# Attention steps laid out anew, with V and output products in three f32r passes

**Profile.** The page is one execution under the profiler, slowest core; times in us unless marked ns, Lnnn a source line. Parts: engine busy times, 40 slices in busy tenths (PEclk is TensorE's granted clock), DMA queues, the critical chain, the costliest instruction groups (busy, mean ns, idle before and its releaser), DMA issues. The chain is left out here.

```text
span 1346.6 us, 20047 instructions
## 1 busy us (share of the span) xinstructions
PE 1267.9 (94%) x6880; PEld 1096.1 (81%) x6880; DVE 690.3 (51%) x1600; ACT 627.3 (47%) x1215; POOL 555.8 (41%) x354
## 2 busy tenths in 40 slices
PE   4999999999999998999999999988899999799996
PEld 4878888888888887888888888877687888688885
DVE  4444444454544464354545454545445656754545
ACT  2544545445554555565555545433535524334231
POOL 2664557456547455466635643211340220202210
PEclk9999999999999999999999999999899999899999
DMA  2331201111112111121111101000000000001000
GB/s 90 83 110 25 55 21 44 28 48 44 28 42 49 28 28 39 25 55 40 24 28 48 44 24 40 5 17 1 16 2 16 16 1 16 9 9 48 9 9 31
DMA packets 41138, 43.66 MB, mean 32 GB/s; under 512 B 12616, under 2 KB 35656, under 8 KB 40784
## 3 DMA queue, kind: packets, MB, share of 16 engines
q1 hardware_dynamic: 40752, 42.32, 12.3%
q10 hardware_dynamic: 288, 0.07, 0.0%
HBM read 20.36 MB, written 2.10 MB: 17 GB/s over the span
## 5 line engine op out<-in xcount | busy, mean ns | idle before, releaser
L776 DVE CUSTOM_DVE_ANT_0 ring<-ring,hidden 128x128 f32<-128x128 f32 (+7 forms) x256 | 195.1, 764 | 287.2 <-PE ring L498 286.5
L529 PE MATMUL mix<-exps_turned,v_sb 128*128 128x256 f32 (+1 forms) x1280 | 303.4, 360 | 0.0
L498 PE MATMUL ring<-kT,qT 128*128 128x512 f32 (+3 forms) x1152 | 265.3, 361 | 16.0 <-ACT exps L650 15.0
L529 PEld LDWEIGHTS mix<-exps_turned,v_sb 128*128 128x128 f32 x1280 | 229.8, 190 | 26.0
L650 ACT ACTIVATE exps<-ring,neg_max 128x128 f32<-128x128 f32 (+7 forms) x256 | 189.4, 740 | 118.6 <-DVE neg_max L776 114.3
L659 ACT ACTIVATE exps_turned<-turned 128x512 f32<-128x512 f32 (+1 forms) x160 | 88.8, 555 | 281.7 <-PE turned L512 281.6
L498 PEld LDWEIGHTS ring<-kT,qT 128*128 128x128 f32 x1152 | 185.3, 190 | 39.3 <-ACT exps L650 16.9
L798 DVE SCALAR_TENSOR_TENSOR y_sb<-ring,inv_sum,y_sb 128x256 f32<-128x256 f32 x256 | 112.1, 480 | 135.3 <-PE ring L540 135.3
L868 POOL TENSOR_TENSOR cos_part<-taken,cos_sb 128x1024 f32<-128x1024 f32 x38 | 89.8, 2362 | 215.4 <-ACT taken L623 215.4
L512 PE MATMUL turned<-ident,exps 128*128 128x128 f32 x1152 | 178.6, 273 | 0.0
L512 PEld LDWEIGHTS turned<-ident,exps 128*128 128x128 f32 x1152 | 143.3, 142 | 21.6 <-issue 0.2
(11 more groups left out here) (181 smaller groups left out, 1711.3 us busy)
## 6 DMA issues: line engine op xcount, KB each, us to landing
rotated<-taken SPq DMA_DIRECT2D x76, 256.0 KB, 3.7
raw_q<-in_L_attn_Wq_dram SPq DMA_DIRECT2D x32, 128.0 KB, 3.4
raw_o<-in_L_attn_Wo_dram SPq DMA_DIRECT2D x32, 128.0 KB, 3.6
y_sb<-in_L_attn_x_dram SPq DMA_DIRECT2D x2, 1024.0 KB, 7.9
exps_and_mu<-in_L_ffn_mu_dram SPq DMA_DIRECT2D x1, 2048.0 KB, 9.4
ffn_w_sb<-in_L_ffn_W_dram SPq DMA_DIRECT2D x16, 128.0 KB, 2.5
ffn_w_sb<-in_L_ffn_W_dram SPq DMA_DIRECT2D x8, 256.0 KB
out_dram<-y_sb SPq DMA_DIRECT2D x4, 512.0 KB, 3.4
```

The costliest lines, as they stand in the source:

```text
L498: last = nc.tensor.matmul(ring_cols(item, lo, hi - lo), qT[:, H % QUERIES, a, i * P:(i + 1) * P], kT[:, G % 2, m, lo:hi], start=k == 0, st ...
L529: last = nc.tensor.matmul(out, v_sb[:, G % 2, j * P:(j + 1) * P], exps_turned[:, n % HELD, cols], start=j == 0, stop=alone)
L776: nc.vector.tensor_tensor_reduce(tile, tile, hidden[:, N - width:N], -1.0, 3.0e38, ALU.add, ALU.min, neg_max[:, H % 2, i:i + 1]).then_inc( ...
```

**Starting point.**

| | before |
|---|---|
| time, median of 3 runs | 1348.91 us (1347.94 to 1350.91) |
| the profiled execution | 1348.43 us, span 1346.6 us |
| TensorE matmuls (PE) busy | 1267.9 us, 94% |
| TensorE weight loads (PEld) busy | 1096.1 us, 81% |
| VectorE (DVE) busy | 690.3 us, 51% |
| ScalarE (ACT) busy | 627.3 us, 47% |
| GpSimd (POOL) busy | 555.8 us, 41% |
| mean granted TensorE clock | 0.987 |

**Reference program.**

```
q = (x @ Wq).reshape(b, n, 16, 128).transpose(0, 2, 1, 3)
k = (x @ Wk).reshape(b, n, 4, 128).transpose(0, 2, 1, 3)
v = (x @ Wv).reshape(b, n, 4, 128).transpose(0, 2, 1, 3)
q, k = apply_rotary(q, cos, sin), apply_rotary(k, cos, sin)
k, v = jnp.repeat(k, 4, axis=1), jnp.repeat(v, 4, axis=1)
scores = einsum('bhid,bhjd->bhij', q, k) / sqrt(128)
attn = softmax(where(causal, scores, min), axis=-1)
out = einsum('bhij,bhjd->bhid', attn, v) * head_scale
x = layernorm(x + out.transpose(0, 2, 1, 3).reshape(b, n, 2048) @ Wo)
x = layernorm(x + soft_moe_ffn(x))     # 16 experts of 128 slots
```

**Modification.** Off the diagonal (p < w), the turned exps are split into a high part (ScalarE) and a low part (VectorE, from the PSUM bank and the high part), V is split likewise once for each key group, and the V product is three f32r passes. Tiles on the diagonal stay plain f32. The output product is also three f32r passes: mixed is split by ScalarE and VectorE, Wo by GpSimd. The items of the ten steps are placed anew, so that each step uses the ring for at most one item of two banks or two of one bank; outputs come in pairs. Score tiles 4 to 7 are made as two halves of equal width (tile 4 as 320 and 320 columns, not 512 and 128). SBUF for it comes from single buffers of raw and split weights: k and v share one, and q has one.

```diff
@@ -59,10 +59,11 @@
     def weigh(H, w, p):
         plan.append(("weigh", H, w, p))
         if p == w:
-            deferred.extend([("invert", H, w), ("mixed_copy", H, w)])
-
-    def output(H, w):
-        plan.extend([("output", H, w), ("add_output", H, w)])
+            deferred.extend([("invert", H, w), ("mixed_hi", H, w), ("mixed_lo", H, w)])
+
+    def output(H, *ws):
+        plan.extend([("output", H, w) for w in ws])
+        plan.extend([("add_output", H, w) for w in ws])
 
     def turn_x(b, c):
...
@@ -143,52 +144,63 @@
         following, ahead = H + 1 < total, H + 2 < total
         G, place = H // share, H % share
         group_ahead = G + 1 < sequences * groups
-        if n == (0 if H else 4):
-            if H + 3 < total:
-                weights("q", H + 3)
-            if group_ahead and place in (0, 1):
-                weights("kv"[place], G + 1)
+        if n == (0 if H else 4) and group_ahead:
+            if place == 0:
+                weights("k", G + 1)
+            if place == 2:
+                weights("v", G + 1)
+        if n == 2 and H + 3 < total:
+            weights("q", H + 3)
         if n == 4 and following:
             out_weights(H + 1)
         if H == 0 and n == 2 and sequences > 1:
             plan.append(("load_x", 1))
-        plan.extend([("turn_exps", H, w, p), ("copy_a" if step % 2 == 0 else "copy_b", H, w, p)])
-        settle()
-        if n in (0, 2):
-            top(H, 6 + n // 2)
-        if H == 0 and n == 1:
-            split_rope("q", 1)
-        if n == 1 and ahead:
-            rope("q", H + 2)
+        plan.append(("turn_exps", H, w, p))
+        if p == w:
+            plan.append(("copy_b" if w % 2 else "copy_a", H, w, p))
+        else:
+            plan.extend([("exps_hi", H, w, p), ("exps_lo", H, w, p)])
+        if step >= 2:
+            weigh(*flow[step - 2])
+        if n != 1:
+            settle()
+        if n == 0:
+            top(H, 6)
+        if n == 1:
+            if H == 0:
+                split_rope("q", 1)
+            if ahead:
+                rope("q", H + 2)
+            settle()
+        if n == 2 and H:
+            output(H - 1, 2, 3)
+        if n == 3:
+            top(H, 7)
         if following:
-            for i in {4: (0, 1), 5: (2,), 6: (3,), 7: (4,), 8: (5,)}.get(n, ()):
+            for i in {4: (2, 3), 5: (0, 1), 7: (4,), 8: (5,)}.get(n, ()):
                 top(H + 1, i)
-        if n == 5 and group_ahead:
+        if n == 6:
+            output(H, 0, 1)
+        if n == 9 and group_ahead:
             if place == 1:
                 rope("k", G + 1)
             if place == 2:
                 plan.append(("project", "v", G + 1))
                 deferred.append(("take", "v", G + 1))
-        if n == 9 and group_ahead and place == 2:
-            plan.extend([("turn_v", G + 1), ("v_copy", G + 1)])
+            if place == 3:
+                plan.extend([("turn_v", G + 1), ("v_copy", G + 1), ("v_hi", G + 1), ("v_lo", G + 1)])
         if n == 7 and ahead:
             split_rope("q", H + 2)
-        if n == 1 and group_ahead and place == 2:
+        if n == 6 and group_ahead and place == 2:
             split_rope("k", G + 1)
-        if H == 1 and n in (7, 9) and sequences > 1:
-            turn_x(1, (n - 7) // 2)
-        if step >= 2:
-            weigh(*flow[step - 2])
-        if n == 3 and H:
-            output(H - 1, 3)
-        if n in (4, 6, 9):
-            output(H, {4: 0, 6: 1, 9: 2}[n])
+        if H in (0, 12) and n == 9 and sequences > 1:
+            turn_x(1, H // 12)
         early(H, n)
     weigh(*flow[-2])
     weigh(*flow[-1])
     settle()
     settle()
-    output(total - 1, 3)
+    output(total - 1, 2, 3)
...
-    HELD = 3
+    HELD = 2
+    diagonals = [tile for tile in flow if tile[1] == tile[2]]
+    inner = [tile for tile in flow if tile[1] != tile[2]]
+    slot_at = {tile: n for tiles in (diagonals, inner) for n, tile in enumerate(tiles)}
     windows = [item[1:] for item in plan if item[0] == "output"]
     window_at = {window: n for n, window in enumerate(windows)}
-    takes = [item[1:] for item in plan if item[0] == "take"]
+    takes = [item[1:] for item in plan if item[0] == "take" and item[1] != "v"]
     ropes = [item[1:] for item in plan if item[0] == "rope_add"]
...
+        raw_q = sb("raw_q", [P, KT, DH])
         raw_o = sb("raw_o", [P, D])
-        wk_sb = sb("wk_sb", [P, 2, KT, DH], F32R)
-        wv_sb = sb("wv_sb", [P, 2, KT, DH], F32R)
-        wq_sb = sb("wq_sb", [P, 2, 2, KT, DH], F32R)
-        wo_sb = sb("wo_sb", [P, 2, D])
+        wkv_sb = sb("wkv_sb", [P, 2, KT, DH], F32R)
+        wq_sb = sb("wq_sb", [P, 2, KT, DH], F32R)
+        wo_sb = sb("wo_sb", [P, 2, 2, D], F32R)
         hidden = sb("hidden", [P, N])
...
+
+        def turned_by(H, w, p):
+
+            return ("copy_b" if w % 2 else "copy_a") if p == w else "exps_lo"
 
...
                         pe.wait_ge(done["rope_lo"], count("rope_lo", "q", H))
                         if G:
                             pe.wait_ge(done["rope_lo"], count("rope_lo", "k", G))
                     free_ring(item)
                     width = (i + 1) * P
-                    for lo in range(0, width, BANK):
-                        hi = min(width, lo + BANK)
+                    piece = width if i < 4 else width // 2
+                    for half in range(width // piece):
                         for k, (a, m) in enumerate(PARTS):
-                            last = nc.tensor.matmul(ring_cols(item, lo, hi - lo), qT[:, H % QUERIES, a, i * P:(i + 1) * P],
-                                                    kT[:, G % 2, m, lo:hi], start=k == 0, stop=k == 2)
+                            last = nc.tensor.matmul(ring_cols(item, half * BANK, piece), qT[:, H % QUERIES, a, i * P:(i + 1) * P],
+                                                    kT[:, G % 2, m, half * piece:(half + 1) * piece], start=k == 0, stop=k == 2)
                     last.then_inc(done[kind], 1)
                 if kind == "turn_exps":
...
                     H, w, p = which
                     n, G, window = flow_at[tuple(which)], H // SHARE, window_at[H, w]
-                    pe.wait_ge(done["copy_b" if n % 2 else "copy_a"], n // 2 + 1)
+                    pe.wait_ge(done[turned_by(H, w, p)], count(turned_by(H, w, p), H, w, p))
                     if p == 0:
                         if window >= 2:
-                            pe.wait_ge(done["mixed_copy"], window - 1)
+                            pe.wait_ge(done["mixed_lo"], window - 1)
                         if w == 0:
                             pe.wait_ge(done["v_copy"], count("v_copy", G))
+                            pe.wait_ge(done["v_lo"], count("v_lo", G))
                     for half in range(2):
                         j = 2 * p + half
                         alone = p == w and half == 1
                         out = mix[:, window % 2, P:PAIR] if alone else mix[:, window % 2, 0:PAIR]
                         cols = slice(PAIR, 3 * P) if alone else slice(half * PAIR, (half + 1) * PAIR)
-                        last = nc.tensor.matmul(out, v_sb[:, G % 2, j * P:(j + 1) * P], exps_turned[:, n % HELD, cols],
-                                                start=j == 0, stop=alone)
+                        if p == w:
+                            last = nc.tensor.matmul(out, v_sb[:, G % 2, j * P:(j + 1) * P], exps_turned[:, slot_at[H, w, p] % 2, cols],
+                                                    start=j == 0, stop=alone)
+                        else:
+                            for k, (a, m) in enumerate(PARTS):
+                                last = nc.tensor.matmul(out, v_parts[:, G % 2, a, j * P:(j + 1) * P],
+                                                        exp_parts[:, slot_at[H, w, p] % HELD, m, cols], start=j == 0 and k == 0, stop=False)
                     last.then_inc(done[kind], 1)
                 if kind == "output":
 
                     H, w = which
                     window = window_at[H, w]
-                    pe.wait_ge(done["mixed_copy"], window + 1)
-                    pe.wait_ge(done["scale_out"], count("scale_out", H))
+                    pe.wait_ge(done["mixed_lo"], window + 1)
+                    pe.wait_ge(done["out_lo"], count("out_lo", H))
                     free_ring(item)
                     for t in range(2):
-                        last = nc.tensor.matmul(ring_cols(item, t * D, D), mixed[:, window % 2, t * P:(t + 1) * P], wo_sb[:, H % 2, :],
-                                                start=True, stop=True)
+                        for k, (a, m) in enumerate(PARTS):
+                            last = nc.tensor.matmul(ring_cols(item, t * D, D), mixed[:, window % 2, a, t * P:(t + 1) * P], wo_sb[:, H % 2, m, :],
+                                                    start=k == 0, stop=k == 2)
                     last.then_inc(done[kind], 1)
 
...
```

(135 more changed lines are left out.)

16 lines of the change are left out of this document (7 added, 9 removed).

**Forecast.** TensorE was taken to bound the attention stage: 1348.9 - 33 (f32r passes) - 3 (tile 4) - 6 (exp waits) + 3 (new waits and start) = 1310 us, with a range of 1284 to 1340 us.

**After the run.** Change in run time: -3.7%.

The changed kernel takes 1300.22 us (median of 4 runs, 1296.22 to 1302.27) against 1349.91 us before (1347.94 to 1351.96): a ratio of 0.9628, 95% interval 0.9600 to 0.9656, or 49.7 us less. The profiled execution of it took 1299.83 us.

A forecast was written before the change was run, and what follows sets the result against it.

The forecast's parts named there:

- TensorE bounds the stage, so the sum is one of its time: Attention stage, about 60 to 895 us: matmuls busy 736.9 of 750 us, VectorE 372 us, ScalarE 394 us.
- 640 products a launch, 52 ns less each, 33 us: Inner V and output products: three f32r passes take 384 ns against 436 ns in plain f32, saving 33 us.
- The low parts and the longer chain cost about 2 us: ScalarE then VectorE read every inner tile, plus mixed's low part: few new waits, 2 us in all.
- The layout takes 6 us of waits away, tile 4 gives 3 us: Regular ring use removes about 6 of 11.8 us waiting for exps; score tile 4 as two 320-column pieces saves 3 us.
- The start loses about 1 us by single weight buffers: At the kernel's start, single weight buffers were expected to cost about 1 us.
- The FFN stage stays as it was: The FFN stage, after attention, was expected to be unchanged.
- Slower by a wait of over 1 us in each head for the serial chain: VectorE's queue of high part, low part, row maximum makes TensorE wait; time near 1360 us; chance of slower 0.14.

**Why the prediction was right, and which steps missed.**

The main cause of the faster time is the f32r passes: they cut the V and output products from 362.8 to 317.9 us of TensorE's time. TensorE was the bound before and after. Their worth in the end time is less, 30.9 us: with all products in plain f32 in the new layout the kernel took 1331.1 us, with the passes 1300.2 us. The other 19.5 us come from the rest of the change: the layout, with the score pieces and the buffers. (They are counted from 1350.65 us, which the kernel before took beside that run, and not from 1349.91 us, so the two parts add up to 50.4 and not to 49.7 us.)

- **TensorE bounds the stage, so the sum is one of its time.** Right. It was busy for 98% of the stage before and after, while VectorE and ScalarE went from half to not quite two thirds.
- **640 products a launch, 52 ns less each, 33 us.** The mechanism was right and the size too small. The pass of 256 columns was put at 128 ns, from the 55 groups of three such passes in the window: their mean busy time, less the last pass, divided by two. The prediction took them all for score tile 1. Only 28 are; the other 27 are the second piece of tile 5, behind a pass of 512 columns, and are busy for 521 ns (median), which gives 119 ns a pass. Those of tile 1 come behind passes of 128 columns; their first pass is recorded with 173 ns from start to start and the group with 569 ns, and that drew the mean up. Only two of them began in a wait. The starts of before have a median of 119 ns for all such passes and 216 ns for an f32 instruction of 256 columns. After the change an inner V product took 369 ns and an output product 363 ns, in place of 437 and 435 ns. That is 44.9 us (about 43 without the time of the scores that is recorded in V products), 10 to 12 us more than forecast.
- **The low parts and the longer chain cost about 2 us.** Too small. With the split work kept and one plain product in place of the three passes, the kernel took 1337.3 us, 6.2 us more than with plain products and no split work. With all passes, TensorE's idle time in the stage after 60 us is 13.4 us, against 5.4 us with plain products, and the scores are 2.8 us longer (211.1 against 208.3). So about 11 of the 44 us come back in the attention stage, 8 as recorded waits and 3 as longer scores. The passes alone, with the split work in both kernels, are worth 37.1 us (1337.3 against 1300.2 us). The price for the other engines was forecast well, 3 and 2 us a head: the split work keeps VectorE busy for 71.6 us more and ScalarE for 52.3 us more in 700 us, some 2.8 and 2.0 us a head. What failed is the step from there to 2 us of new waits on TensorE.
- **The layout takes 6 us of waits away, tile 4 gives 3 us.** The waits were under-sized. With plain products, the new layout has 5.4 us of idle time where the old one had 16.8: 11.4 us. The scores gave 5.9 us more and the transposes 2.2 us. Putting scores, projections and outputs back at their old steps, with the passes kept, costs 14.4 us (1314.6 us) and brings the idle time to 25.7 us. Cutting the score tiles into their old pieces again shows 2.5 us in the scores and 0.9 us in time, within the spread, so tile 4 is near its estimate of 3 us in the trace, and the time doesn't show it.
- **The start loses about 1 us by single weight buffers.** The size is right: idle time in the first 60 us went from 9.2 to 10.4 us. The reason is not shown: with the same buffers and plain products it was 9.6 us.
- **The FFN stage stays as it was.** Its code did; its time grew by 3.6 us, with 10.2 us more at the lower clock.
- **Slower by a wait of over 1 us in each head for the serial chain.** It did not come. TensorE waited 2.3 us in all for low parts, in 32 heads. VectorE was busy for 64% of the stage and ScalarE for 63%, so there was room for them.

The sum of 39 us for the gain against 49.7 us measured is short by the layout. The under-sized gain of the passes and their under-sized cost nearly cancel, which is luck: the forecast had 31 us net for them, and 30.9 us were measured. The layout was forecast at 9 us less 1 for the start, and was worth 19.5 us.

What stays open: 3 of the 6 us of the split work are no recorded waits but a little more time in projections (1.2 us), output (0.8 us) and V products (0.5 us), and no run tells why. No run tries the other parts of the layout alone either: the V products ahead of the ring use, and the single weight buffers.

**What to carry to other kernels.**

Price a TensorE operation by the distance between starts within a group, and by its median. The mean busy time of short groups mixes groups behind matmuls of different widths, so look at what runs before them. Where TensorE is the bound, replacing a plain f32 product by three f32r passes pays at 256 columns: it held TensorE for 16% less. Estimated from the starts below, it would lose at 128, so leave the narrow ones. Ask for such a change twice: what the passes save, and what the split work of the other engines takes back. Here 44 us were saved on TensorE and 31 us of them reached the end time.

Placing the work so that each step uses the shared PSUM ring once is worth trying by itself: it brought 14.4 us with the passes in. That the split work would have cost more in the old places is not shown. From the kernel before, with plain products in the old places (1350.65 us), to passes with scores, projections and outputs in the old places (1314.6 us) it is 36.0 us, but this step has equal score pieces and the new place of V products in it, too.

**What the runs showed of the hardware.**

- A plain f32 product runs as two instructions, of 216 ns each for 256 columns and 109 ns for 128. The f32r pass took (medians of starts) 110 ns for 128 columns, 119 for 256, 147 for 320, 178 for 384, 206 for 448 and 233 for 512. These are at the full clock. From 256 columns on, a pass costs its columns at 2.4 GHz plus 12 to 20 ns; from 128 to 256 it rises by 9 ns only.
- The floor of about 110 ns is near the weight load. The Trainium skill gives, in "TensorE: Matmul & The Clock Gate", section "LDWEIGHTS (loading the stationary operand)", columns divided by 1.2 as its ns, 107 ns for 128 columns, and says under "Back-to-back issue gap" that the spacing of matmuls is set by load and matmul together. The trace's spacing fits: every pass here loads 128 columns, and 128 moving columns, which would stream in 53 ns at 2.4 GHz, take 110 ns; a plain f32 instruction with a single moving column, behind a load of 128, took 112 ns, too. The trace's own records of these loads last longer, 190 ns each, and overlap. No run here changed the columns of a load for f32r passes, so that the load sets the floor is not shown. With the floor, three passes of 128 columns would take 330 ns against 218 ns for one plain product. This is an estimate from the starts; no run tried it on the diagonal's narrow product.
- Score tile 4 as 512 and 128 columns is 3 x 233 + 3 x 110 = 1029 ns, as two of 320 it is 6 x 147 = 882 ns. The medians of the tile itself were 980 ns before, with 52 ns more recorded in the matmul behind it, and 888 ns after. For 768 columns the same comparison gives 1056 against 1068 ns (1054 and 1070 ns measured): equal halves pay for 640 columns, where the rest is 128 wide, and not for 768.
- Where an f32r pass follows plain f32, its start is recorded 28 to 31 ns after that instruction's start, and the pass then lasts longer by what is missing (418 ns from start to start at 512 columns, behind an f32 instruction of 256). Both together take what they take elsewhere, so the switch itself costs next to nothing, but busy times of groups at such a boundary shift between kernels.
- The first of three f32r passes of 128 columns is recorded some 50 ns short (60 ns from start to start in place of 110 ns, behind a pass of 512 columns), and the next wider matmul behind the three is 52 to 54 ns longer (268 in place of 216 ns for f32 of 256 columns, 173 in place of 119 ns for an f32r pass). The two nearly cancel, so this, too, reads as a shift and not as a cost. It is what misled the price of 128 ns.
